# A GpSimd scan in two parts instead of three, with the recurrence, an expert block, a retention and a cross-attention rewritten

## What was changed

The scan gets one pause instead of two: after the 112th row it waits for L1_ffn, then runs its 145 other rows without a stop. `L2Attn` and `L3Xattn` become `Units`, with units of two tiles and several in flight. In `L2Attn` the mixing is folded into two matmuls per projection, the normalization and the reciprocal (as a logarithm and an exponential) run on ScalarE, and the sigmoid's denominator is multiplied into the quotient's. In `L2Ffn` the normalization moves from VectorE to ScalarE, the expert weights are made in two halves, and the start values are added inside the group. In `L3Attn` the Silu of ScalarE becomes two exponentials and a logarithm on ScalarE and a product on VectorE, and the output projection waits for that product. `L3Xattn` applies the scale and bias of the queries while they are copied from PSUM. The core of the diff:

```diff
@@ Memory
-    PAUSES = [(28, "L1_ffn"), (54, "L2_attn")]
+    PAUSES = [(28, "L1_ffn")]
...
@@ L2Attn
-class L2Attn(Block):
+class L2Attn(Units):
...
     name = "L2_attn"
-    vsteps = 17
...
+        def exponents(i, p):
+            e.wait_ge(self.k_r.sem, self.k_r.at(i))
+            if late(i, 0, 1, 1):
+                e.wait_ge(self.exp.sem, self.exp.at(i - 1))
+            e.tensor_tensor_scan(flat(self.pp), flat(self.wdec), flat(self.k[p]), -1e38, ALU.add, ALU.max).then_inc(self.pp_r.sem, 1)
+            e.wait_ge(self.pp_r.sem, self.pp_r.at(i))
+            pb, pn = self.pp[:, :, before], self.pp[:, :, now]
+            e.scalar_tensor_tensor(out=self.p[:, 0], in0=pb, scalar=self.neg[:, 1:2], in1=pn, op0=ALU.add, op1=ALU.subtract)
+            e.tensor_tensor(self.p[:, 1], self.k[p][:, :, now], pn, ALU.subtract).then_inc(self.arg.sem, 1)
+            e.tensor_tensor(self.mx[:], self.kt[p][:], pb, ALU.max).then_inc(self.mx_r.sem, 1)
+            e.wait_ge(self.mx_r.sem, self.mx_r.at(i))
+            if late(i, 0, 1, 2):
+                e.wait_ge(self.sum_r.sem, self.sum_r.at(i - 2))
+            e.tensor_tensor(self.q[p][:, 1], self.kt[p][:], self.mx[:], ALU.subtract)
+            e.tensor_tensor(self.q[p][:, 2], pb, self.mx[:], ALU.subtract).then_inc(self.arg.sem, 1)
+        def recurrences(i, p):
+            e.wait_ge(self.exp.sem, self.exp.at(i, 1))
+            e.wait_ge(self.v_r.sem, self.v_r.at(i))
+            e.tensor_tensor(self.ev[:, :, now], self.e2[p][:, :, now], self.v[p][:], ALU.mult).then_inc(self.ev_r.sem, 1)
+            e.wait_ge(self.ev_r.sem, self.ev_r.at(i))
+            e.tensor_tensor_scan(self.ab[:, 0].rearrange("p b s -> p (b s)"), flat(self.e1[p]), flat(self.ev), 0.0, ALU.mult, ALU.add)
+            e.tensor_tensor_scan(self.ab[:, 1].rearrange("p b s -> p (b s)"), flat(self.e1[p]), flat(self.e2[p]), 0.0, ALU.mult, ALU.add)\
+                .then_inc(self.ab_r.sem, 1)
+            e.wait_ge(self.exp.sem, self.exp.at(i))
+            e.tensor_tensor(self.q[p][:, 0], self.q[p][:, 1], self.v[p][:], ALU.mult)
+            e.wait_ge(self.ab_r.sem, self.ab_r.at(i))
+            if late(i, 0, 1, 1):
+                e.wait_ge(self.o_r.sem, self.o_r.at(i - 1))
+            for j in range(2):
+                ins = e.tensor_tensor(self.nd[:, j], self.q[p][:, 2], self.ab[:, j, :, before], ALU.mult)
+            ins.then_inc(self.nd_r.sem, 1)
+            e.wait_ge(self.nd_r.sem, self.nd_r.at(i))
+            e.tensor_tensor(self.nd[:], self.nd[:], self.q[p][:, 0:2], ALU.add).then_inc(self.sum_r.sem, 1)
+            e.wait_ge(self.sum_r.sem, self.sum_r.at(i))
+            e.scalar_tensor_tensor(out=self.nd[:, 1], in0=self.er[p][:], scalar=1.0, in1=self.nd[:, 1], op0=ALU.add, op1=ALU.mult)\
+                .then_inc(self.den_r.sem, 1)
+        def quotient(i):
+            e.wait_ge(self.rc_r.sem, self.rc_r.at(i))
+            if late(i, 0, 1, 1):
+                e.wait_ge(self.y_ps.sem, self.y_ps.at(i - 1))
+            e.tensor_tensor(self.o[:], self.nd[:, 0], self.rc[:], ALU.mult).then_inc(self.o_r.sem, 1)
+        def add(i):
+            e.wait_ge(self.y_ps.sem, self.y_ps.at(i))
+            xs = n_.X[:, bass.ds(i * 2, 2), :]
+            e.tensor_tensor(xs, PS[:, 3, 0:self.NU].rearrange("p (j d) -> p j d", j=2), xs, ALU.add).then_inc(self.added.sem, 1)
+        def step(n, p):
+            if self.among(n - 1):
+                quotient(n - 1)
+            if self.among(n + 1):
+                exponents(n + 1, 1 - p)
+            if self.among(n):
+                recurrences(n, p)
+            if self.among(n - 1):
+                add(n - 1)
+                self.statistics(e, n - 1)
+        setup()
...
+        def norm(i, p):
+            if late(i, 0, 1, 2):
+                e.wait_ge(self.xT_ps.sem, self.xT_ps.at(i - 2))
+            for j in range(2):
+                t = bass.ds(i * 2 + j, 1)
+                ins = e.activation(self.xn2[p][:, j, :], n_.X[:, t, :].rearrange("p o d -> p (o d)"), ACT.Identity, bias=self.negmean[:, t], scale=n_.rstd[:, t])
+            ins.then_inc(self.xn_r.sem, 1)
...
+        def values(i, p):
+            e.wait_ge(self.vr_ps.sem, self.vr_ps.at(i))
+            if late(i, 0, 1, 2):
+                e.wait_ge(self.den_r.sem, self.den_r.at(i - 2))
+            e.copy(self.v[p][:], seqs(PB[1][:, 0:self.NU]))
+            e.activation(self.er[p][:], seqs(PB[1][:, self.NU:]), ACT.Exp, scale=-1.0).then_inc(self.v_r.sem, 1)
...
+        def reciprocals(i):
+            e.wait_ge(self.den_r.sem, self.den_r.at(i))
+            if late(i, 0, 1, 1):
+                e.wait_ge(self.o_r.sem, self.o_r.at(i - 1))
+            e.activation(self.rc[:], self.nd[:, 1], ACT.Ln).then_inc(self.log_r.sem, 1)
+            e.wait_ge(self.log_r.sem, self.log_r.at(i))
+            e.activation(self.rc[:], self.rc[:], ACT.Exp, scale=-1.0).then_inc(self.rc_r.sem, 1)
+        def step(n, p):
+            if self.among(n + 2):
+                keys(n + 2, p)
+            if self.among(n + 1):
+                values(n + 1, 1 - p)
+                exps(n + 1, 1 - p)
+            if self.among(n + 3):
+                rowsT(n + 3, 1 - p)
+            if self.among(n + 4):
+                norm(n + 4, p)
+            if self.among(n):
+                reciprocals(n)
+        self.steps(e, step)
...
+        def mixed(o, j, p):
+            e.matmul(o, self.wx[:, j, 0, :], self.xs[p][:, :, 1:33], start=True, stop=False)
+            return e.matmul(o, self.wx[:, j, 1, :], self.xs[p][:, :, 0:32], start=False, stop=True)
...
@@ TokenMoE
-    def weights_of(self, e, i, p):
+    def weights_of(self, e, i, p, t):
         c = self.rt
         e.wait_ge(c.sem, c.next(i))
         iota = self.net.const("iota14")[:, 0:self.E]
-        for j in range(4):
+        for j in (t, t + 1):
             e.tensor_scalar(self.cw[p][:, j, :], iota, self.idf[:, j, 0:1], self.top[:, j, 0:1], ALU.is_equal, ALU.mult)
             ins = e.tensor_scalar(self.one[:, j, :], iota, self.idf[:, j, 1:2], self.top[:, j, 1:2], ALU.is_equal, ALU.mult)
...
@@ L2Ffn
         def group(i, p, last):
             c.start()
             e.wait_ge(self.bias_ps.sem, self.bias_ps.at(i))
-            e.tensor_tensor(self.acc[:], PB[6][:, :].rearrange("p (j d) -> p j d", j=4), self.xn[:], ALU.add).then_inc(c.sem, 1)
-            e.wait_ge(c.sem, c.next(i))
-            if not last:
-                self.norm(e, i + 1)
+            e.tensor_tensor(self.acc[:], PB[6][:, :].rearrange("p (j d) -> p j d", j=4), self.xn[:], ALU.add).then_inc(self.init_r.sem, 1)
+            e.wait_ge(self.init_r.sem, self.init_r.at(i))
             for x in range(self.E):
                 self.combine(e, i, x, p)
                 if last:
                     continue
-                if x == 5:
+                if x == 6:
                     self.exponents(e, i + 1)
-                if x == 7:
+                if x == 8:
                     self.probs(e, i + 1)
-                if x == 8:
+                if x == 9:
                     self.largest(e, i + 1)
-                if x == 9:
+                if x == 10:
                     self.shares(e, i + 1)
-                if x == 10:
-                    self.weights_of(e, i + 1, 1 - p)
                 if x == 11:
+                    self.weights_of(e, i + 1, 1 - p, 0)
+                if x == 12:
+                    self.weights_of(e, i + 1, 1 - p, 2)
                     self.both_weights(e, i + 1, 1 - p)
             e.wait_ge(self.acc_r.sem, self.acc_r.at(i))
...
+        def norm(i):
+            if late(i, 0, 1, 1):
+                e.wait_ge(self.init_r.sem, self.init_r.at(i - 1))
+            for j in range(4):
+                t = bass.ds(i * 4 + j, 1)
+                ins = e.activation(self.xn[:, j, :], self.net.X[:, t, :].rearrange("p o d -> p (o d)"), ACT.Identity, bias=self.negmean[:, t],
+                                   scale=self.net.rstd[:, t])
+            ins.then_inc(self.xn_r.sem, 1)
...
                     up(i, x + 1, p)
                 elif not last:
                     up(i + 1, 0, 1 - p)
+                if x == 0:
+                    weightsT(i, p)
                 self.down(e, i, x, w["w2"])
+                if x == 0:
+                    bias(i)
                 if last:
                     continue
-                if x == 2:
+                if x == 4:
                     self.transpose_xn(e, i + 1, PB[6])
-                if x == 4:
+                if x == 5:
                     self.logits(e, i + 1, 1 - p)
...
@@ L3Attn
+        def silu(i, p):
+            e.wait_ge(self.gs_r.sem, self.gs_r.at(i))
+            e.tensor_tensor(flat(self.sg[p]), PS[:, 5, :], flat(self.sg[p]), ALU.mult).then_inc(self.sg_r.sem, 1)
...
                     decay(n + 1, t, 1 - p)
+            if self.among(n + 1):
+                silu(n + 1, 1 - p)
...
         def gate(i, p):
             if late(i, 0, 1, 2):
                 e.wait_ge(self.o_r.sem, self.o_r.at(i - 2))
```

(290 more changed lines are left out.)

269 lines of the change are left out of this document (122 added, 147 removed).

## What the kernel has to compute

```python
# L2_attn: a recurrence over the 32 positions of a sequence, for each feature
def step(carry, kv):
    aa, bb, pp = carry
    kt, vt = kv
    ww = u + kt
    p = jnp.maximum(pp, ww)
    e1, e2 = jnp.exp(pp - p), jnp.exp(ww - p)
    y = (e1 * aa + e2 * vt) / (e1 * bb + e2)
    ww2 = pp + w
    p2 = jnp.maximum(ww2, kt)
    e1b, e2b = jnp.exp(ww2 - p2), jnp.exp(kt - p2)
    return (e1b * aa + e2b * vt, e1b * bb + e2b, p2), y
# L2_ffn: 14 experts, two chosen for each row
# L3_xattn: a memory M of 8 x 8 for each sequence and head, scanned over the 257 rows of the context
def step(M, inputs):
    kt, vt, bt, at = inputs
    Mk = jnp.einsum('bhij,bhj->bhi', M, kt)
    erase = at[..., None, None] * jnp.einsum('bhi,bhj->bhij', Mk, kt)
    write = bt[..., None, None] * jnp.einsum('bhi,bhj->bhij', vt, kt)
    return (M - erase + write, None)
out = jnp.einsum('bhij,bthj->bthi', M, q).reshape(Bq, Tq, Dm) @ Wo.T + bo
# order of the layers
# L0_xattn L0_attn L0_ffn | L1_xattn L1_attn L1_ffn | L2_xattn L2_attn L2_ffn | L3_xattn L3_attn L3_ffn
x = x + layer(_layernorm(x))
```

## Baseline

| quantity | value |
| --- | --- |
| time, median of 3 runs | 4657.53 us (4652.19 to 4662.95) |
| profiled execution, time / span | 4657.71 us / 4656.1 us |
| TensorE matmul busy | 3738.9 us (80%) |
| VectorE busy | 2923.8 us (63%) |
| ScalarE busy | 2266.1 us (49%) |
| GpSimd busy | 2489.6 us (53%) |
| third cross-attention L2_xattn ends | 3064.4 us |
| recurrence L2_attn ends | 3318.9 us |
| expert block L2_ffn ends | 3840.0 us |
| last cross-attention L3_xattn ends | 4045.3 us |
| retention L3_attn ends | 4274.8 us |

### Its profile

How to read it: one execution, slowest core, us unless ns; L and a number is a source line. 1 busy time by engine, 2 the same in 40 slices (tenths; PEclk the granted TensorE clock), 3 DMA queues, 4 the chain that set the end, 5 groups by cost and what they waited for, 6 DMA issues and landing times.

```text
span 4656.1 us, 81325 instructions
## 1 busy us (share of the span) xinstructions
PE 3738.9 (80%) x25074; PEld 2752.6 (59%) x25074; DVE 2923.8 (63%) x6412; ACT 2266.1 (49%) x5505; POOL 2489.6 (53%) x1869
## 2 busy tenths in 40 slices
PE   6776999998786778878888888842398896677998
PEld 3443666665675678867766666721266665554665
DVE  5666566666768668556666666667666654354655
ACT  6776666665564656345454545422233331165222
POOL 5999999999400000099999999500499980000000
PEclk9999899999899999889999999975699995588999
DMA  5554211212000000011110111100000000000000
GB/s 179 183 182 152 68 59 59 61 50 67 14 0 3 15 12 1 37 44 39 36 39 28 39 35 39 30 33 0 10 21 14 20 10 5 27 0 0 1 1 18
DMA packets 120987, 190.03 MB, mean 41 GB/s; under 512 B 10448, under 2 KB 89040, under 8 KB 119968
## 3 DMA queue, kind: packets, MB, share of 16 engines
q1 hardware_dynamic: 111584, 137.97, 9.0%
q0 software_dynamic: 9280, 50.53, 3.4%
HBM read 133.61 MB, written 54.85 MB: 40 GB/s over the span
## 4 chain that ended last, share of the span: by engine, by line
PE 60%; DVE 22%; issue 9%; ACT 8%; DVEq 1%; DMA 0%; SPq 0%; ACTq 0%
PE banks L1292 5%; PE banks L3420 4%; PE banks L3439 4%; PE banks L1398 3%; PE banks L3385 3%; PE banks L3457 2%; PE banks L1533 2%; PE banks L1534 2%; PE banks L2903 2%; PE banks L2890 2%; PE banks L3431 2%; PE banks L2867 2%; PE banks L3417 1%; DVE L_xattn_e L3609 1%; PE banks L2920 1%
## 5 line engine op out<-in xcount | busy, mean ns | idle before, releaser
L2614 POOL TENSOR_TENSOR memory_t<-memory,memory_scan 128x1024 f32<-128x1024 f32 x257 | 606.9, 2361 | 1121.8 <-DVE stats L383 760.4
L2626 POOL TENSOR_TENSOR memory<-memory,memory_t 128x1024 f32<-128x1024 f32 x257 | 606.0, 2358 | 20.1
L2624 POOL TENSOR_TENSOR memory_t<-memory_mk,memory_scan 128x1024 f32<-128x1024 f32 x257 | 505.9, 1968 | 20.1
L1292 PEld LDWEIGHTS banks<-w,L_ffn_hidden 128*128 128x128 f32 x2816 | 346.3, 194 | 106.6 <-issue 81.1
L1292 PE MATMUL banks<-w,L_ffn_hidden 128*128 128x128 f32 x2816 | 348.1, 277 | 19.8 <-DVE L_ffn_acc L1281 19.8
L2616 POOL TENSOR_TENSOR memory_t<-memory_t 128x512 f32<-128x512 f32 x257 | 330.6, 1286 | 20.1
L3600 DVE TENSOR_REDUCE L_xattn_negmax<-banks 128x2 f32<-128x514 f32 x256 | 177.1, 692 | 247.5 <-PE banks L3420 247.0
L1281 DVE SCALAR_TENSOR_TENSOR L_ffn_acc<-banks,L_ffn_expertweights,L_ffn_acc 128x128 f32<-128x128 f32 x672 | 189.0, 344 | 216.8 <-PE banks L1292 215.8
L3027 ACT ACTIVATE L_xattn_e<-banks,L_xattn_negmax 128x257 f32<-128x257 f32 x512 | 238.1, 472 | 111.6 <-DVE L_xattn_negmax L3122 108.0
L3420 PE MATMUL banks<-L_xattn_cT,w 128*128 128x257 f32 x1024 | 272.2, 390 | 0.0
L1368 ACT ACTIVATE L_ffn_hidden<-banks,w 128x512 f32<-128x512 f32 x224 | 153.0, 687 | 217.8 <-PE banks L1398 211.0
(11 more groups left out here) (548 smaller groups left out, 9738.7 us busy)
## 6 DMA issues: line engine op xcount, KB each, us to landing
scan_inputs<-memory_og SPq DMA_DIRECT2D x64, 768.0 KB, 3.6
memory_scan<-scan_inputs POOLq DMA_DIRECT2D x64, 768.0 KB, 4.5
L_xattn_cx<-in_context SPq DMA_DIRECT2D x256, 128.0 KB, 2.2
memory_rows<-in_context SPq DMA_DIRECT2D x65, 256.0 KB, 3.7
L_xattn_mb<-mask_bias SPq DMA_DIRECT2D x32, 257.0 KB
w<-in_w_L_xattn SPq DMA_DIRECT2D x1, 4160.0 KB, 12.5
w<-in_w_L_ffn SPq DMA_DIRECT2D x1, 3669.0 KB, 11.3
w<-in_w_L_ffn SPq DMA_DIRECT2D x1, 3076.0 KB, 9.8
```

Of the source, the lines that this page charges most:

```text
L1292: ins = e.matmul(self.net.PB[4 + x % 2][:, j * P:(j + 1) * P], self.h[:, (2 * x + k) % 4, j * P:(j + 1) * P], w[:, a:a + P], start=(k == 0 ...
L2614: e.tensor_tensor(self.t1[:], self.M[:], ka, ALU.mult).then_inc(c.sem, 1)
L2624: e.tensor_tensor(self.t1[:], self.mk[:].rearrange("p i (h o) -> p i h o", o=1).to_broadcast(full), ku, ALU.mult).then_inc(c.sem, 1)
L2626: ins = e.tensor_tensor(self.M[:], self.M[:], self.t1[:], ALU.add)
```

## Forecast, written ahead of the run

The bound was said to differ by stage, VectorE in the recurrence. Plus 170, minus 66, minus 65, minus 8 and plus 3 were summed to plus 34: 4692 us, range 4600 to 4745, with chance 0.65 for slower.

## Measured

Change in run time: -1.1%.

The changed kernel takes 4603.36 us (median of 5 runs, 4586.76 to 4625.64), against 4657.53 us before: a ratio of 0.9886, 95% interval 0.9853 to 0.9919. It is 54 us faster; 34 us slower was forecast.

What follows compares the result with a forecast made beforehand.

Steps and rivals of the forecast that it cites:

- The mechanism in the recurrence: Recurrence beside the scan: VectorE operations with all operands in SBUF are granted one per GpSimd operation, 15 to a unit.
- The first step that failed: Recurrence: about 24 us a unit, 390 us for 16 units, 30 setup; from 254.5 to about 425 us, plus 170.
- The second step that failed: Last cross-attention: pipelined in half-size units with fewer VectorE operations, from 205.3 to about 140 us, minus 65.
- the layers ahead: End of the third cross-attention: slower VectorE there adds 3 us.
- The expert block: Expert block nearly free of the scan, normalization on ScalarE: about 455 us instead of 521.0, minus 66.
- The retention: Retention: three 1.28 us table loads fewer per unit, output projection waits about 2 us: minus 8 in all.
- The rival: Recurrence near 175 us if VectorE gets several operations in per boundary; kernel about 4460 us; chance of faster 0.29.

## Looking back

### Why the prediction was wrong

**The main cause.** The kernel became 54 us faster because the rewritten blocks gain more than the scan's new schedule loses. With the rewritten blocks and the old three-part scan the kernel took 4406.86 us, 246 us less than the 4653.34 us of the kernel before that ran beside it. Taking the second pause out then lost 196.5 us of that: 4603.36 us. With the second pause taken out of the old blocks alone the kernel took 4752.93 us, 100 us more than before.

**The mechanism in the recurrence was forecast, and held.** The forecast was that a VectorE operation whose operands all lie in SBUF is let through about once per GpSimd instruction. With the scan beside it a unit of 15 such operations came every 22.2 us ((3444.0 - 3110.8) / 15, by the quotients of the first and last unit), in which GpSimd ran 14.5 instructions; without it every 7.8 us ((3205.5 - 3088.9) / 15). The class was drawn too wide. The 15 operations each read two SBUF tensors; normalizations on one tensor wait too (before, four took 7.83 us beside the scan, against 0.34 us each alone), but the statistics, also on one, took 0.29 us with and without the scan. When the three largest GpSimd instructions of a row were cut in two, with the same elements, it came every 18.2 us and the stage fell from 383.2 to 320.3 us. The Trainium skill, page "SBUF — State Buffer", section "SBUF: two separate sides", says that a VectorE instruction with two SBUF inputs contends with a GpSimd instruction that reads SBUF, and that whichever starts first blocks the other for the whole instruction. The trace agrees for VectorE: the subtraction at line 1031, of two SBUF tensors, took 2.18 us beside the scan, ending just after a GpSimd instruction, and 0.42 us without it, while the addition from PSUM took 0.41 us beside it.

**The first step that failed is the size of the recurrence's term: plus 170 us was forecast, plus 128.7 measured.** A unit was put at just over two scan rows, about 24 us, 16 units at 390 us and the setup at 30, in all about 425. A scan row did take 11.1 us and a full unit just over two of them, 22.9 us; the last period, which prepares no next unit, took 13.3. At the mean of 22.2 us, 16 units make 355 us instead of 390, and that is 35 of the 41 us. What is left of the 383.2 us is 28, near the 30 for the setup. A good part of the miss was rounding: 15 operations at seven to a row of 11 us are 23.6 us, 377 for 16 units; 390 and 425 put 13 and 5 us on top.

**The second step that failed is the last cross-attention: minus 65 us was forecast, minus 96.1 measured.** The 140 us assumed for the pipelined stage rested on no row for its step. TensorE ran 522 matmuls in both kernels; its idle time fell from 70 to 16 us and its busy time from 134.9 to 92.7. So 54 us are idle time taken out and 42 us are shorter matmul work, for which the forecast had no term. Two things shortened it. The granted clock rose from 0.50, the lower of its two levels of 1.2 and 2.4 GHz, to a mean of 0.63. And the bias of the output projection, a matmul over one row before, is now one over 128 rows padded with zeros. Before, and then after, both at a granted clock of 0.50:

```profile
3913.49 0.79 PE L339 MATMUL banks<-w,consts 1*128 1x128 f32 x2
3914.21 0.80 PE L341 MATMUL banks<-w,L_xattn_oT 128*128 128x128 f32 x2
3914.93 0.79 PE L339 MATMUL banks<-w,consts 1*128 1x128 f32 x2
```

```profile
3931.51 0.63 PE L3927 MATMUL banks<-L_xattn_bor,consts 128*128 128x128 f32 x2
3931.94 0.64 PE L3928 MATMUL banks<-w,L_xattn_oT 128*128 128x128 f32 x2
3932.37 0.63 PE L3927 MATMUL banks<-L_xattn_bor,consts 128*128 128x128 f32 x2
```

Two bias and two output matmuls took 1.44 us before and 0.86 after. The stage has 32 such fours, so this is about 19 of the 42 us, which leaves about 23 for the clock; both are estimates from these rows. Why the four take longer with the one-row matmul is not shown.

These two misses are 41 and 31 us to the fast side, more than the 34 us by which the forecast lay above zero. Small terms add to them: the last expert block was 5.6 us shorter and the layers ahead 0.8 us shorter where plus 3 was forecast.

**The expert block came out close to the forecast, minus 66 us, measured minus 69.8, with some luck in the sum.** Eight groups at 49 + 5 us are 432 us, so the 455 us of the forecast held 23 us that it did not name. Measured are groups of 52.8 us, 422 in all, and 28.8 us around them. Old and rewritten blocks, each with the scan in three and in two parts, show which half of the change does it. With all but six scan rows off it, the old block takes 456.5 us and the rewritten one 451.2; with the scan beside it, 521.0 and 483.5. So 64.5 of the 69.8 us are the scan gone, and the rewriting (normalization on ScalarE, expert weights in halves) is worth 37.5 us where the scan runs beside it and 5.3 where it does not.

**The retention was forecast at minus 8 us and measured at minus 10.6.** The mean step of its 16 units, between two gated products, fell from 12.68 to 12.09 us. The three table loads of 1.28 us in a step are gone, and TensorE's output projection now waits some 1.9 us in most units for the product on VectorE, as forecast; the balance was 0.6 us to a step, where 8 us for 16 units were forecast. The Trainium skill, page "ScalarE: Activation LUTs", section "What ACT_TABLE_LOAD costs", gives about 1283 ns for the load itself. The trace agrees: the loads of the last expert block average 1283 ns.

**The rival did not come about.** It said that VectorE would get several operations in at each boundary and the kernel take about 4460 us with the recurrence near 175 us. The recurrence beside the scan stayed near one operation per GpSimd instruction, 15 to 14.5. What the pipelined recurrence can do without the scan, 145.6 us, was reached only with the pause put back.

### What to carry to other kernels

Before work is moved beside a stage, count there the VectorE operations that wait for GpSimd (those on two SBUF tensors and the normalizations did, the statistics did not) and the instructions of the GpSimd work: at one for each, a unit with 15 such operations of some 0.4 to 0.7 us went from 7.8 to 22.2 us. Put such work beside a stage whose VectorE has slack or reads PSUM: 47 scan rows beside the rewritten expert block made it 32 us longer than 6 did, while 34 rows beside the recurrence made it 238 us longer. When a change holds a rewriting and a new schedule, cross the two before either is credited; here the one gained 246 us and the other gave 196.5 of them back.

### What the runs showed that was not expected

Cutting a GpSimd instruction in two, with no semaphore between the halves, also lets VectorE in between them, and the shorter instructions gained about 41 us for the kernel (4603.36 to 4562.79 us) although GpSimd had more of them to run and a scan row beside the recurrence took 12.3 us instead of 11.1.

The last expert block takes 375.7 us after and with the rewritten blocks and the scan in three parts, against 381.3 and 381.2 us with the old blocks, at a mean granted clock of 0.97 against 0.96. Its code hardly changed. With the shorter GpSimd instructions, where this block has the code of the changed kernel, it took 378.8 us, so about half of the difference also appears between profiles of the same code. The cause stays open.
